# First batches prepared across three stage borders of a four-stage kernel, time mix's first batch by channel tiles, and three items of attention's steps reordered

### What does this kernel compute?

```python
# time mix: 32 heads of 16 channels
xa = ln(x); sx = shifted(xa) - xa
t = tanh((xa + sx*maa_x) @ maa_w1)            # then five mixes, one for each of w, k, v, r, g
xv = xa + sx*(maa_v + t_v @ maa_w2_v)         # xk, xw, xr, xg in the same way
w = exp(-exp(time_decay + tanh(xw @ decay_w1) @ decay_w2))
r, k, v, g = xr@Wr.T, xk@Wk.T, xv@Wv.T, silu(xg@Wg.T)
# scan over 256 steps: out = r @ (faaaa*k v^T + s); s = k v^T + w*s
x = x + (groupnorm(out) * g) @ Wo.T
# channel mix
xc = ln(x); xk2, xr2 = xc + sxc*fmaa_k, xc + sxc*fmaa_r
x = x + sigmoid(xr2 @ fWr.T) * (square(relu(xk2 @ fWk.T)) @ fWv.T)
# self attention, then cross attention on ctx: 16 heads of 32
x = x + softmax(mask(q k^T / sqrt(32))) v @ w_o + b_o
# MLP, 2048 hidden
x = x + gelu(ln(x) @ w1 + b1) @ w2 + b2
```

### Which lines change?

Four things change.

1. Time mix's start. Layer norm no longer waits for the mixing weights, 13 instead of 22 warming pairs run before it, and the first batch's v, k and r are projected in tiles of 128 channels, in an order in which the first tiles of v, k, w and r come early. v's tiles go to HBM one by one, four units instead of three are loaded ahead, and units start as their tile of k or r is there.
2. Time mix to channel mix. Tiles that both stages hold (`Bridge`) carry channel mix's first layer norm and the split weights fWk and fWr: they are loaded, normalised, turned and split in time mix's last batch, the low parts in its `finish`.
3. Attention to MLP. Tiles that both stages hold (`Tail`) carry the first quarter of w2, split, and the first gelu of the MLP; two chunks of w1 are already loaded.
4. Attention's steps. The mix of the last four heads' values comes before the turn in step 1, `spread_inverse` comes between the halves of k's projection in step 2 (with its copy on ScalarE moved up), and the source's high part is written in step 4 instead of 5, with its low part ahead of `residual`.

```diff
-WARM = 22
+WARM = 13
@@ time mix, SyncE and TensorE, start
-                    for u in range(2 * c, min(2 * c + 2, RING - 1)):
+                    for u in range(2 * c, min(2 * c + 2, RING)):
                         load_unit(0, 0, u)
-                first_v()
+                first_tile("v", 0, 0, proj_0, 0).then_inc(first_ps.sem, 1)
                 mixer(0, 2)
+                first_tile("v", 1, 0, y_0, 0).then_inc(first_ps.sem, 1)
...
-                project(0, 1, "k")
+                first_tile("k", 0, 1, proj_2, 0).then_inc(first_ps.sem, 1)
+                first_decay_hidden()
                 mixer(0, 3)
-                decay_hidden(0)
-                decay_out(0)
+                first_tile("v", 2, 0, y_2, 0).then_inc(first_ps.sem, 1)
+                pe.wait_ge(first_out.sem, FIRST_K0)
+                decay_out(0, first_ps)
                 mixer(0, 4)
-                project(0, 3, "r")
+                first_tile("r", 0, 2, y_0, FIRST_V1).then_inc(first_ps.sem, 1)
+                first_tile("k", 1, 1, y_2, FIRST_V2).then_inc(first_ps.sem, 1)
...
@@ time mix, VectorE
             def start():
                 ln.vector_moments(dve, 0, 0, with_eps=False)
+                norm_input(0)
                 scale_weights()
-                norm_input(0)
...
             def finish(n):
+                for i in range(4):
+                    split.vector_lo(dve, i)
                 norm_rstd(n)
@@ time mix, SyncE, last batch
+                if not next_batch:
+                    load_next(0, mix_scaled)
+                    load_next(1, now_ps)
+                    load_next(2, ln.normed_done)
+                    load_next(3, proj_ps)
                 for u in range(RING + 2, UNITS):
                     load_unit(n, par, u)
@@ time mix, ScalarE, last batch
                 g_out(n, par)
+                if not next_batch:
+                    next_weights((0, 1))
...
+                if not next_batch:
+                    for part in range(2):
+                        next_turned_out(part)
@@ channel mix, VectorE
             def first():
-                norm(0, 0)
-                for i in range(2):
-                    split.vector_lo(dve, i)
                 mix(0)
                 mixed_lo(0, "k", k_ps)
                 mixed_lo(0, "r", r_ps)
-                for i in range(2, 6):
+                for i in range(2):
                     split.vector_lo(dve, i)
@@ attention, VectorE and ScalarE, finish
                 invert_sums(n, n % 2)
+                for i in (14, 15):
+                    resplit.vector_lo(dve, i)
                 normalise(n)
                 mixed_low(n, 1)
+                ff_square()
                 for t in range(TT):
                     residual(n, t)
+                ff_gelu()
...
-                for g in range(2):
-                    ff_pre(g)
+                ff_pre(0)
+                act.wait_ge(ff_cube_done.sem, 1)
+                act.activation(tail.src[:, :, :], tail.src[:, :, :], ACT.Tanh, scale=0.7978845608028654)\
+                   .then_inc(ff_tanh_done.sem, 1)
+                ff_pre(1)
@@ attention, TensorE, step
-                if s == 2 and prev_batch:
-                    spread_inverse(n - 1)
+                if s == 1 and prev_batch:
+                    mix(n - 1, 1 - par, 3)
                 if s >= 1:
                     turn(n, s - 1)
...
-                if s == 1 and prev_batch:
-                    mix(n - 1, 1 - par, 3)
...
-                    project(k_ps, wk, src_parts[layer], 0, 1)
+                    project(k_ps, wk, src_parts[layer], 0, 1, (lambda: spread_inverse(n - 1)) if prev_batch else None)
@@ MLP, VectorE and TensorE
             def first():
-                square(0, 0)
-                for i in range(2):
+                square(0, 1)
+                for i in range(4):
                     split.vector_lo(dve, i)
 
             def step(n, par, first=False):
-                gelu(n, 0)
-                square(n, 1)
-                if first:
-                    for i in range(2, 4):
-                        split.vector_lo(dve, i)
+                if not first:
+                    gelu(n, 0)
+                    square(n, 1)
...
                 hidden(n, 2)
+                output(n, 0)
                 if first:
                     pe.wait_ge(split.done.sem, 2)
-                output(n, 0)
+                hidden(n, 3)
                 if first:
                     pe.wait_ge(split.done.sem, 4)
-                hidden(n, 3)
-                if first:
-                    pe.wait_ge(split.done.sem, 6)
                 output(n, 1)
```

More of the change, by code:

```diff
@@ L79, in credit, with __init__, sb, twice @@
         eng.sem_inc(c.sem, c.per)
+class Bridge:
+    def __init__(self, ctx, nc):
+        def sb(name, shape):
+            return ctx.enter_context(nc.sbuf_tensor(f"bridge_{name}", shape, F32, side="right"))
+        def twice(name, shape, later_shape):
+            with nc.sbuf_tensor(f"bridge_{name}_part", later_shape, F32R, side="right") as part:
+                pass
+            return sb(name, shape), part
+        self.w, parts = zip(*[twice(f"w{i}", [P, CT, C], [P, CT, C]) for i in range(3)])
+        self.mixed, self.wr_lo = zip(*[twice(f"mixed{i}", [P, CT, L], [P, CT // 2, C]) for i in range(2)])
+        self.wk, self.wr_hi = parts[:2], parts[2]
+        self.kT = sb("kT", [P, CT, L + 1])
+        self.fixed = sb("fixed", [P, 2, P])
+        self.vecs = sb("vecs", [P, len(CHAN_VECS), CT])
+        self.prev = sb("prev", [P, B, CT])
+class Tail:
+    def __init__(self, ctx, nc):
+        def sb(name, dtype=F32R):
+            return ctx.enter_context(nc.sbuf_tensor(f"tail_{name}", [P, CT, L], dtype, side="right"))
+        self.qT = [sb(f"qT_{part}") for part in ("hi", "lo")]
+        self.kT = [sb(f"kT_{part}") for part in ("hi", "lo")]
+        self.src = sb("src", F32)
+        self.src_parts = [sb(f"src_{part}") for part in ("hi", "lo")]
+        self.w2 = [[a[:, :, :].rearrange("p (a b) l -> p a (b l)", a=2) for a in (self.qT[part], self.kT[part])]
+                   for part in range(2)]
 class Shared:
@@ L258, in split_product, with time_mix @@
     return pe.matmul(out, a[1], b[0], start=False, stop=stop)
-def time_mix(nc, held, x_in, x_out, first_state, v_rows, weights):
+def time_mix(nc, held, x_in, x_out, first_state, v_rows, weights, bridge):
     with ExitStack() as ctx:
@@ L296, in time_mix @@
         shift = sb("shift", [P, CT, L])
-        mixed = [sb(f"mixed{i}", [P, CT, L]) for i in range(3)]
+        mixed = [*bridge.mixed, sb("mixed2", [P, CT, L])]
         mix_act = sb("mix_act", [P, len(MIXES), L])
@@ L300, in time_mix @@
         decay_e = [sb(f"decay_e{i}", [P, CT, L]) for i in range(2)]
-        kT = [sb(f"kT{i}", [P, CT, L + 1]) for i in range(2)]
+        kT = [bridge.kT, sb("kT1", [P, CT, L + 1])]
         vT = sb("vT", [P, CT, L + 1])
@@ L323, in time_mix @@
         first_in = sem("first_in", 0)
+        mix_in = sem("mix_in", 0)
         proj_in = sem("proj_in", 0)
@@ L375, in time_mix @@
         x_added = sem("x_added", 1, 3)
+        next_in = sem("next_in", 0)
+        next_chunks = [(weights["fWk"][:, c:c + 2, :], bridge.wk[0][:, c:c + 2, :], bridge.wk[1][:, c:c + 2, :], C) for c in (0, 2)]
+        next_chunks += [(weights["fWr"][:, c:c + 2, :], bridge.wr_hi[:, c:c + 2, :], bridge.wr_lo[c // 2][:, :, :], C) for c in (0, 2)]
+        stages = [t[:, :, :].rearrange("p a b -> p (a b)") for t in (shift, rkf, x[1], mixed[2])]
+        split = SplitWeights(ctx, nc, "tm", sem, next_chunks, 4, stages)
         def turn_free(eng, n, part):
-            if part == 0:
+            if part == 0 and n == B:
+                eng.wait_ge(now_done.sem, now_done.all(B - 1))
+                eng.wait_ge(y_normed.sem, y_normed.all(B - 2))
+            elif part == 0:
                 eng.wait_ge(now_done.sem, now_done.all(n - 2))
@@ L401, in _ @@
             sp.dma_start(x[0][:, :, :], x_in[0, :, :].rearrange("(t p) c -> p t c", p=P)).then_inc(x_loaded.sem, 16)
-            loads = [(vecs, "time_vecs"), (fixed, "fixed"), (prev, "prev1"), (w_mix1, "maa_w1"), (w_mix2, "maa_w2")]
-            for tile, name in loads:
+            for tile, name in [(vecs, "time_vecs"), (fixed, "fixed"), (prev, "prev1")]:
                 sp.dma_start(tile[:, :, :], weights[name]).then_inc(first_in.sem, 16)
+            for tile, name in [(w_mix1, "maa_w1"), (w_mix2, "maa_w2")]:
+                sp.dma_start(tile[:, :, :], weights[name]).then_inc(mix_in.sem, 16)
             def load_x(n, par):
@@ L604, in unit_read @@
                 buf = unit[u % RING]
+                if n == 0 and c < CT - 1:
+                    dve.wait_ge(first_out.sem, first_of_r[c])
+                elif n == 0:
+                    dve.wait_ge(proj_out.sem, proj_out.at(0, R))
                 dve.wait_ge(scanned.sem, scanned.at(n, u + 1))
@@ L638, in start @@
                 add(0, 1)
+                first_mix(2, mixed[2])
```

(57 more changed lines are left out.)

360 lines of the change are left out of this document (237 added, 123 removed).

### What did one profiled run look like?

How to read it: one execution, slowest core, us unless ns; L and a number is a source line. 1 busy time by engine, 2 the same in 40 slices (tenths; PEclk the granted TensorE clock), 3 DMA queues, 4 the chain that set the end, 5 groups by cost and what they waited for, 6 DMA issues and landing times. The chain is left out here.

```text
span 2023.9 us, 34384 instructions
## 1 busy us (share of the span) xinstructions
PE 1851.8 (91%) x12938; PEld 1486.4 (73%) x12938; DVE 1584.7 (78%) x2713; ACT 970.2 (48%) x2376; POOL 490.5 (24%) x238
## 2 busy tenths in 40 slices
PE   9889899999986589989999999999999878999998
PEld 7657567567653388877888887788778667988997
DVE  4899999999999377657787778778878676666664
ACT  2323323323321254557777778777777732323221
POOL 0354554544545000010010011111111032333221
PEclk9989999999997899989999999999999888999999
DMA  5455555555553323310110113111112230000000
GB/s 199 111 125 137 141 137 142 140 135 133 147 126 113 121 83 112 115 59 12 43 53 33 53 48 110 48 48 48 48 59 79 84 120 22 21 22 22 22 22 21
DMA packets 65397, 167.65 MB, mean 83 GB/s; under 512 B 9552, under 2 KB 20688, under 8 KB 56400
## 3 DMA queue, kind: packets, MB, share of 16 engines
q1 hardware_dynamic: 60880, 157.06, 26.7%
q10 hardware_dynamic: 4352, 8.39, 1.2%
HBM read 140.27 MB, written 25.17 MB: 82 GB/s over the span
## 5 line engine op out<-in xcount | busy, mean ns | idle before, releaser
L707 POOL TENSOR_TENSOR tm_unit<-tm_unit,tm_kT 128x2040 f32<-128x2040 f32 x64 | 266.5, 4165 | 354.8 <-DVE tm_unit L606 215.2
L1826 ACT ACTIVATE at_prob<-at_low,at_low_min 128x256 f32<-128x256 f32 x512 | 253.6, 497 | 167.6 <-DVE at_low_min L1638 162.8
L599 DVE TENSOR_TENSOR_SCAN tm_unit<-tm_wide,tm_unit 128x512 f32<-128x512 f32 x256 | 291.7, 1201 | 0.3
L256 PE MATMUL shared_banks<-shared_lnT_hi,shared_w_hi 128*128 128x256 f32 x896 | 259.0, 289 | 5.0 <-ACTq L2363 2.7
L1630 DVE TENSOR_TENSOR at_low<-shared_banks,at_mask_neg 128x512 f32<-128x512 f32 x256 | 164.6, 685 | 125.4 <-PE shared_banks L1965 108.8
L258 PE MATMUL shared_banks<-shared_lnT_hi,shared_w_lo 128*128 128x256 f32 x896 | 254.0, 284 | 0.0
L257 PE MATMUL shared_banks<-shared_lnT_lo,shared_w_hi 128*128 128x256 f32 x896 | 254.0, 284 | 0.0
L1638 DVE CUSTOM_DVE_ANT_0 at_low<-at_low,at_mask_add 128x256 f32<-128x256 f32 x512 | 208.4, 462 | 0.0
L1762 POOL TENSOR_TENSOR at_res<-at_res,at_bo 128x1024 f32<-128x1024 f32 x16 | 39.1, 2441 | 630.4 <-DMA at_res<-x_stage 630.4
L256 PEld LDWEIGHTS shared_banks<-shared_lnT_hi,shared_w_hi 128*128 128x128 f32 x896 | 172.1, 192 | 12.9 <-issue 3.1
L257 PEld LDWEIGHTS shared_banks<-shared_lnT_lo,shared_w_hi 128*128 128x128 f32 x896 | 172.3, 192 | 1.0
(11 more groups left out here) (247 smaller groups left out, 4429.1 us busy)
## 6 DMA issues: line engine op xcount, KB each, us to landing
tm_unit<-v_rows SPq DMA_DIRECT2D x64, 1024.0 KB
at_x<-x_stage SPq DMA_DIRECT2D x16, 512.0 KB, 4.5
at_res<-x_stage SPq DMA_DIRECT2D x16, 512.0 KB
x_stage<-at_res SPq DMA_DIRECT2D x16, 512.0 KB
shared_stage<-in_w SPq DMA_DIRECT2D x12, 512.0 KB, 4.5
cm_x<-x_stage SPq DMA_DIRECT2D x9, 512.0 KB, 5.5
tm_x<-in_x SPq DMA_DIRECT2D x8, 512.0 KB, 16.1
tm_res<-in_x SPq DMA_DIRECT2D x8, 512.0 KB, 11.7
```

Source lines behind the costliest of these rows:

```text
L256: pe.matmul(out, a[0], b[0], start=start, stop=False)
L599: r = dve.tensor_tensor_scan(buf[:, i, :], decays, buf[:, i, :], 0.0, ALU.mult, ALU.add)
L707: pool.tensor_tensor(buf[:, :, 1:L], buf[:, :, 1:L], kT[par][:, c, 1:L].unsqueeze(1).broadcast_to([P, UW, L - 1]), ALU.mult)\
L1826: r = act.activation(prob[h % LIVE][:, t, :], low[h % LIVE][:, t, :], ACT.Exp, bias=low_min[h % LIVE][:, t:t + 1], scale=-1.0, accum_out=r ...
```

### What were the times without the change?

| what | value |
|---|---|
| median of 3 runs | 2033.02 us (2028.38 to 2036.36) |
| profiled execution | 2025.65 us, span 2023.9 us |
| mean granted TensorE clock | 0.965 of full speed |
| busy | TensorE 91%, VectorE 78%, ScalarE 48%, GpSimd 24% |
| 0 to 61 us (until the first scan) | VectorE busy 34.1 of 61.0 us |
| 143 to 614 us (time mix in its rhythm) | VectorE busy 75.2 to 77.0 us of each 78 or 79 us |
| 663 to 710 us (time mix to channel mix) | TensorE busy 22.9 of 47 us, clock 0.78 |
| 760 to 1600 us (to attention's end) | TensorE busy 93 to 98%, clock 0.97 to 1.00 |
| 1646 to 1690 us (the MLP's first batch) | TensorE busy 31.4 of 44 us, clock 0.50 to 0.97 |
| 1700 to 2024 us (the other batches of the MLP) | TensorE busy 318.2 of 324 us, clock 1.00 |

### Did it help?

The edit saved 0.84% of the run time.

| | before | changed |
|---|---|---|
| median of 7 runs | 2030.71 us (2028.38 to 2039.65) | 2014.92 us (2008.98 to 2020.97) |
| ratio, 95% interval | | 0.9916 (0.9894 to 0.9937) |
| span of the profiled execution | 2023.9 us | 2010.1 us |
| mean granted TensorE clock | 0.965 | 0.969 |

The change made the kernel 0.84% faster, about 17 us where 41 were forecast. The single runs of either kernel spread by 11 to 12 us, so of a difference between single profiles only what comes back in other profiles is to be believed.

A forecast was written before the change was run, and what follows sets the result against it. It took three borders as bound by chains of short steps, time mix between them by VectorE, the rest by TensorE. 15 + 8 + 16 + 4 = 43 us, 41 counted, gave 1992 us, range 1979 to 2008 us.

The forecast's parts named there:

- 15 us at the start: Time mix's start: first scan near 46 us instead of 60.81 us, later holes of the first batch close; 15 us off.
- 8 at the border of time mix and channel mix: From time mix's last store to channel mix's first product: 12 us go, about 4 come back; net 8 us off.
- 16 at the MLP's border: Attention to MLP: VectorE work moves into attention's finish, TensorE's wait and half clock go; 16 us off, less a later barrier.
- 4 in attention's steps: Attention's steps: of waits summing to 5.2 and 4.4 us, perhaps 4 us are won.
- one gelu and two low parts: Attention to MLP: about 12 us of VectorE work leave this stretch for attention's finish, where VectorE idles.
- every wait and the half clock: Attention to MLP: TensorE's 7.35 us wait for split weights and its clock of 0.50 go with the moved work.
- 12 us off the border: Time mix to channel mix: of 22 us, about 4 of barrier and 5 of mixing and splitting stay; 12 go.
- give back about 4 us: Time mix's last batch: its norm on VectorE and 2 MB of weights beside its unit loads cost about 4 us.
- VectorE is nearly full from there: Time mix's start: after a first scan near 46 us VectorE hardly idles, later first-batch holes close; 15 us off.
- a mix that moved behind the first scan: Time mix's start: some of VectorE's mixing moves behind the first scan; no size of its own was given.
- the danger that the forecast named: Attention: inverse sums inside k's projection make TensorE wait about 2 us in each of 15 batches for ScalarE's copy.

### Why was the prediction wrong, though the kernel did become faster?

**What the measured gain is.** The forecast was 1992 us from 15 us at the start, 8 at the border of time mix and channel mix, 16 at the MLP's border and 4 in attention's steps; measured were 2014.92 us, a ratio of 0.9916. The gain is the MLP's border. With that item alone put back to the old code the ratio was 0.9986 (0.9961 to 1.001). VectorE is the limit there: it splits weights and computes the first gelu while TensorE waits for both. One gelu and the split of a quarter of w2 moved into attention's finish, where VectorE had been busy 4.85 of 17 us; TensorE's waits in the MLP's first 60 us fell from 16.0 to 4.7 us, and the stretch from attention's last residual to the MLP's first result from 72.4 to 59.3 us.

**The MLP's border: mechanism right, size a little too large.** Forecast 16 us, measured 13.1. The step took one gelu and two low parts as 12 us of VectorE; in the rows of the kernel before they take 10.2 us (5.6 and 4.6). It also counted every wait and the half clock as gone. One wait of 4.66 us for the gelu of the MLP's third hidden group remained, and the granted clock of the 10 us around it was 0.66, a mix of its two levels of 1.2 GHz (0.50) and 2.4 GHz (1.00).

**The border of time mix and channel mix: right about the border, wrong about its price.** The forecast took 12 us off the border and 4 us back for the early loads and the norm. The border gave 11.3 us. The price was 13.4 us in time mix's last batch (68.33 us from its first to its last scan, 54.98 before; 70.82 and 71.51 us in two other profiles with the same loads), so this item lost 2 us where 8 were forecast as won. That is the first failed step: the norm and 2 MB of weights beside the unit loads "give back about 4 us". Leaving those 2 MB out, with every other instruction in place, brought the ratio from 0.9916 to 0.9848. Three things work together. ScalarE runs in order and waited 14.35 us for the weights ahead of work that TensorE and VectorE needed. The unit loads beside the 2 MB come late: with ScalarE's splits moved to the end the last batch still took 67.83 us from its first to its last scan (68.33 with them in place), now with GpSimd waiting up to 8.23 us for units. With the loads behind the last unit loads too it took 63.21 us. And VectorE itself has more to do: without the 2 MB the batch took 60.14 us, of which VectorE was busy 59.78 (54.62 of 54.98 before), about 2 us with the early norm and the rest with instructions drawn out while GpSimd's product ran beside them. Two waits that end close together are not worth their lengths one by one: with the first gone, the second held VectorE.

**The start: the term of 15 us was worth 2.** The first scan came 12.7 us earlier, near the forecast (48.08 for 46 us). The second batch's first scan came 2.0 us earlier (140.72 for 142.73 us), and at 140.28 to 143.39 us in the four profiles of variants that kept this start and its loads, so even the 2 us are not certain. The failed step is "VectorE is nearly full from there", with the holes of the first batch closing later. From the first to the third scan now pass 37.35 us instead of 24.30. VectorE was busy 26.36 of them (20.17 before): of the 6.2 us more, 4.7 are a mix that moved behind the first scan, which the forecast named and did not charge, and its second step took 3.51 us beside GpSimd's product instead of 1.23. It was idle for 11.0 us (4.1 before), and most of what was added is a wait of 6.22 us for the third batch's rows. SyncE works in order as well: it issued the second tile of v's store at 33.45 us and could go on only at 52.37 us, since half of that store completed behind two unit loads of 1 MB; the rows' load was issued only at 76.61 us. SyncE had stood as long before the change (37.44 to 57.19 us), but there the rows, issued at 72.51 us, still came before VectorE needed them. With the rows loaded early the scans of the first batch came 4 to 5 us sooner and the second batch's first scan only 0.6 us sooner, because its unit's data took that time instead (7.54 us of waiting). With the unit loads halved on top, it came at 136.08 us. So the unit loads held back about 4 us of the earlier start; in the run without the 2 MB they landed 8.5 us apart (632.90, 641.43 and 649.94 us). The Trainium skill, "DMA: Bandwidth & Descriptors", section "Queues, rings and completion order", says that each DMA engine takes one queue's descriptors in ring order. By that rule a piece of a small store waits on each engine that has the 2 MB ahead of it. Two of the store's four pieces agree (they landed after 17.36 and 17.48 us); the other two landed after 2.06 and 2.50 us, and no run shows why those did not wait.

**Attention's steps.** Forecast 4 us, measured 1.9 in the one pair of traces, which is within what single executions differ by. The wait for the source's low part is gone (4.4 us before), and no wait of TensorE for the inverse sums inside k's projection shows, the danger that the forecast named. (Its price for that danger does not add up: 30 us of waits less half of 41 us lead from 2033 to about 2042 us, not 2036.) Without the MLP's item the other three sum to 0.14% (-0.1% to 0.39%).

**The range** of 1979 to 2008 us was too narrow because the terms were taken as gaps that close. The gaps at the three borders were real and closed, but for two of them time was lost elsewhere: in the first batch behind the earlier start, and in the last batch ahead of the shorter border.

### What carries over to other kernels?

Moving a stage's preparation into the stage before pays where that stage has an idle engine and an idle queue just then, as attention's finish had (VectorE busy 4.85 of 17 us, DMA share 0.19); into a batch that lives on the same DMA queues it only moves the wait, and in an in-order engine it blocks work that has nothing to do with it. Before a prefetch is placed, ask for each in-order program (SyncE's too) what stands behind its wait, and for the queue how many microseconds its bytes take beside what is already flowing. An earlier start is a gain only when the following batches' data can come earlier too: follow it to the next batch's first instruction before it is booked. And where an engine is full, as VectorE was here in 59.78 of 60.14 us, look at the durations of its instructions as well as at its waits: a late neighbour can show as busy time.

### What did the runs show of the hardware that was not expected?

A store of 128 KB in four pieces, issued behind two loads of 1 MB, kept SyncE from its next load for 19 us (33.45 to 52.37 us). The four pieces of 32 KB did not fare alike: the first two landed in 2.06 and 2.50 us, the last two in 17.36 and 17.48 us. In the kernel before, the last two took 18.19 and 18.31 us behind two such loads and 9.94 and 10.16 us behind one, and all four took 1.45 to 1.56 us where none was ahead of them.

A late load also costs by collision. VectorE's product of a unit with r took 2.28 us when GpSimd was not at work beside it, and 5.91 us when GpSimd's product of 4.49 us, delayed by its data, fell into it (in the run with the third batch's rows loaded early). In the 21 cases in the profiles where VectorE's product began while GpSimd's was running, it ended 2.15 us after GpSimd's did. Where VectorE began first, it was GpSimd's that took longer: 5.88 and 5.80 us instead of 3.81 us, in the run with ScalarE's splits moved to the end. The scans, with one full-width input in SBUF and one in PSUM, took their 4.56 us beside the same product. The Trainium skill, "SBUF — State Buffer", section "SBUF: two separate sides", describes a port pair that VectorE and GpSimd share by an exclusive lock, which takes in a VectorE operation with two SBUF inputs against a GpSimd operation that reads SBUF. The trace of that run agrees roughly: VectorE's product began at 133.69 us, GpSimd's ended at 137.45 us, and 3.76 us of waiting plus 2.28 us make 6.04 us, where 5.91 us were taken.

The fastest mean of time mix's rhythm seen here, 75.2 us a batch from the second batch to the last, had half of the unit bytes; with all of them the profiles showed 75.7 to 77.9 us (76.2 before the change). Single batches came 74.5 us apart in seven of the eight profiles, which suggests that the bytes decide how often a batch is slower than that, and not what the fastest one takes. Part of the spread between executions of one kernel seems to lie here; that is read from single profiles and is not proved.
